# Channels of Q and K permuted within a block of 128, so that a store's outer dimension is 16 and not 8

### What is the reference?

```python
b, s, d = x.shape                        # 2, 1024, 512
q = (x @ wq).reshape(b, s, H, HD)        # H = 32, HD = 16
k = (x @ wk).reshape(b, s, H, HD)
v = (x @ wv).reshape(b, s, H, HD)
q = _apply_rotary(q, cos, sin)           # pairs (2i, 2i+1) of a head's channels
k = _apply_rotary(k, cos, sin)
scores = jnp.einsum('bqhd,bkhd->bhqk', q, k) * scale
scores = jnp.where(causal[None, None], scores, jnp.finfo(scores.dtype).min)
probs = jax.nn.softmax(scores, axis=-1)
out = jnp.einsum('bhqk,bkhd->bqhd', probs, v).reshape(b, s, d)
return out @ wo
```

### Which lines change?

Within a block of 128 channels the order was head first: channel d of head h on partition 16 h + d. It is now channel first: partition 8 d + h. The weights `wq` and `wk` are permuted on the host, and so are the tables of sine and cosine, the signs, and the mask that picks a head for `q_diag`. The two channels of a rotary pair lie 8 lanes apart, not 1. The destination of each store is written with the channel as its outer dimension (16) and the head as the next (8); its bytes and their places in HBM are as before. Apart from that, the low part of the last block of the attention's output, which VectorE computes, has a semaphore of its own, `last_low`.

```diff
-        inverted, att_high, att_low = sem("inverted"), sem("att_high"), sem("att_low")
+        inverted, att_high, att_low, last_low = (sem(n) for n in ("inverted", "att_high", "att_low", "last_low"))
...
                 for slot in ((0, 2) if kind == "K" else (0, 1)):
-                    sp.dma_start(dst[:, slot], high_of(kind, d, c).bitcast(F32)).then_inc(done, 16)
+                    sp.dma_start(dst[:, slot].rearrange("h d t -> d h t"), high_of(kind, d, c).bitcast(F32)).then_inc(done, 16)
                 sp.wait_ge(low_ready, r + 1)
-                sp.dma_start(dst[:, 1 if kind == "K" else 2], low[:, r % 2, 0:n].bitcast(F32)).then_inc(low_stored[r % 2], 16)
+                sp.dma_start(dst[:, 1 if kind == "K" else 2].rearrange("h d t -> d h t"), low[:, r % 2, 0:n].bitcast(F32)).then_inc(
+                    low_stored[r % 2], 16)
...
-            swap = [lane ^ 1 for lane in range(32)]
+            swap = [lane ^ HPT for lane in range(32)]
...
-                nc.vector.tensor_tensor(at_hl[:, 1, d, cols], att[:, d, cols], at_hl[:, 0, d, cols].bitcast(F32), ALU.subtract).then_inc(att_low, 1)
+                nc.vector.tensor_tensor(at_hl[:, 1, d, cols], att[:, d, cols], at_hl[:, 0, d, cols].bitcast(F32), ALU.subtract).then_inc(last_low, 1)
...
-                        pe.wait_ge((att_high, att_low)[a], turn)
+                        if a == 1 and d == KT - 1:
+                            pe.wait_ge(last_low, turn - d)
+                        else:
+                            pe.wait_ge((att_high, att_low)[a], turn)
...
-    pair = (np.arange(P) % HD) // 2
-    sign = np.where(np.arange(P) % 2 == 0, -1.0, 1.0).astype(np.float32)
+    pair = np.arange(P) // HPT // 2
+    sign = np.where(np.arange(P) // HPT % 2 == 0, -1.0, 1.0).astype(np.float32)
...
-    consts[np.arange(P), C_HEAD + np.arange(P) // HD] = 1.0
+    consts[np.arange(P), C_HEAD + np.arange(P) % HPT] = 1.0
...
+    def within_head_first(w):
+
+        return np.ascontiguousarray(np.asarray(w).reshape(D, KT, HPT, HD).transpose(0, 1, 3, 2).reshape(D, D))
+
     shared = {
-        "wq": np.ascontiguousarray(L0_attn_wq), "wk": np.ascontiguousarray(L0_attn_wk),
+        "wq": within_head_first(L0_attn_wq), "wk": within_head_first(L0_attn_wk),
```

### Where does the old version spend its time?

How to read it: one execution, slowest core, us unless ns; L and a number is a source line. 1 busy time by engine, 2 the same in 40 slices (tenths; PEclk the granted TensorE clock), 3 DMA queues, 4 the chain that set the end, 5 groups by cost and what they waited for, 6 DMA issues and landing times.

```text
span 188.2 us, 3538 instructions; the slowest of 8 cores (186.1 to 188.2 us)
## 1 busy us (share of the span) xinstructions
PE 167.4 (89%) x1311; PEld 121.9 (65%) x1311; DVE 124.8 (66%) x252; ACT 95.5 (51%) x208; POOL 73.8 (39%) x78
## 2 busy tenths in 40 slices
PE   6435999999999899999979979999899899997692
PEld 2125888867666677767857657767576566875471
DVE  6389487788886553177969967988468440067853
ACT  2065764624543752283447574787893566541110
POOL 8558586466775020004644200078270073002430
PEclk9975699999999999999999999999999999999999
DMA  4999931544846553172343849996549600000002
GB/s 135 213 299 355 318 131 35 190 147 143 240 144 176 186 151 65 13 212 69 87 144 123 240 120 229 362 180 176 202 105 228 143 3 0 0 3 0 0 0 111
DMA packets 15744, 26.72 MB, mean 142 GB/s; under 512 B 1648, under 2 KB 7408, under 8 KB 15728
## 3 DMA queue, kind: packets, MB, share of 16 engines
q1 hardware_dynamic: 15728, 26.51, 49.9%
HBM read 18.11 MB, written 8.39 MB: 141 GB/s over the span
## 4 chain that ended last, share of the span: by engine, by line
PE 74%; DMA 9%; DVE 8%; ACT 3%; issue 3%; SPq 1%; DVEq 0%; ACTq 0%
PE ps L948 28%; PE ps L1026 11%; PE ps L1000 11%; PE ps L1059 9%; DMA v_all<-x 5%; DMA query_stack<-q_parts 4%; PE ps L1086 3%; PE ps L1074 3%; PE ps L1034 2%; PE ps L1003 2%; PE ps L957 1%; ACT q_diag L652 1%; DVE small L745 1%; DVE xT L760 1%; PE ps L1104 1%
## 5 line engine op out<-in xcount | busy, mean ns | idle before, releaser
L672 ACT ACTIVATE probs<-ps 128x384 f32<-128x384 f32 (+3 forms) x88 | 42.9, 522 | 33.1 <-PE ps L1034 23.5
L802 DVE TENSOR_REDUCE max_parts<-ps 128x1 f32<-128x512 f32 x64 | 36.1, 584 | 17.5 <-PE ps L1000 8.9
L1000 PE MATMUL ps<-k_high,q_diag 128*128 128x512 f32 (+2 forms) x96 | 35.2, 401 | 3.4 <-issue 2.7
L948 PE MATMUL ps<-xT,w_hl 128*128 128x512 f32 (+1 forms) x144 | 35.0, 378 | 0.8 <-ACT v_all L661 0.8
L1026 PE MATMUL ps<-query_stack,key_stack 128*128 128x512 f32 (+7 forms) x128 | 34.8, 351 | 0.8 <-DMA query_stack<-q_parts 0.8
L948 PEld LDWEIGHTS ps<-xT,w_hl 128*128 128x128 f32 x144 | 24.2, 196 | 4.1 <-issue 0.9
L948 PE MATMUL ps<-w_hl,xT 128*128 128x512 f32 x96 | 26.2, 402 | 0.0
L1000 PEld LDWEIGHTS ps<-k_high,q_diag 128*128 128x128 f32 x96 | 18.3, 193 | 10.0 <-issue 4.6
L1026 PEld LDWEIGHTS ps<-query_stack,key_stack 128*128 128x128 f32 x128 | 22.5, 195 | 2.9 <-DMA query_stack<-q_parts 0.9
L550 POOL TENSOR_TENSOR rot<-rot,tables 128x512 f32<-128x512 f32 (+1 forms) x9 | 11.6, 1293 | 32.1 <-DVE swapped L769 32.0
L1059 PE MATMUL ps<-probs,v_all 128*32 128x96 f32 (+7 forms) x512 | 20.7, 291 | 0.0
(11 more groups left out here) (100 smaller groups left out, 237.0 us busy)
## 6 DMA issues: line engine op xcount, KB each, us to landing
key_stack<-k_parts SPq DMA_DIRECT2D x8, 768.0 KB, 5.4
k_parts<-k_high SPq DMA_DIRECT2D x16, 256.0 KB
v_all<-x SPq DMA_DIRECT2D x4, 512.0 KB, 8.4
k_parts<-low SPq DMA_DIRECT2D x8, 256.0 KB
query_stack<-q_parts SPq DMA_DIRECT2D x16, 96.0 KB, 6.0
probs<-wv SPq DMA_DIRECT2D x1, 1024.0 KB, 12.5
q_parts<-q_high SPq DMA_DIRECT2D x8, 128.0 KB
raw_end<-wo SPq DMA_DIRECT2D x1, 1024.0 KB, 8.8
```

Of the source, the lines that this page charges most:

```text
L672: nc.scalar.activation(probs_of[b % 2][:, probs_at(u):probs_at(u) + cols], score_bank(g, u)[:, 0:cols], ACT.Exp, scale=SCALE).then_inc(exp ...
L802: nc.vector.tensor_reduce(max_parts[:, i - NB // 2, a:a + 1], src, AX.X, ALU.max).then_inc(max_read, 1)
L948: done = mm(out_ap, stationary(a), moving(b), start=first and p == 0, stop=last_of_group and p == 2)
L1000: last = mm(bank, q_diag[:, g % 2, i].rearrange("p h q -> p (h q)"), k_high[:, g // 2 % 2, a * CHUNK:a * CHUNK + n], start=True, stop=not ...
```

### How long did it take before?

| what | value |
| --- | --- |
| time, median of 3 runs | 191.38 us |
| time of the profiled execution | 189.98 us |
| its span, slowest core (core 1) | 188.2 us |
| spans of the eight cores | 186.1 to 188.2 us |
| PE busy | 167.4 us, 89% of the span |
| DVE busy | 124.8 us, 66% |
| ACT busy | 95.5 us, 51% |
| POOL busy | 73.8 us, 39% |
| chain that ended last | PE 74%, DMA 9%, DVE 8%, ACT 3%, issue 3% |
| in it, `DMA query_stack<-q_parts` | 4% of the span |
| `k_parts<-k_high`, stores | x16, 256.0 KB each |
| `k_parts<-low`, stores | x8, 256.0 KB each |
| `key_stack<-k_parts`, loads | x8, 768.0 KB each, 5.4 us to landing |
| `query_stack<-q_parts`, loads | x16, 96.0 KB each, 6.0 us to landing |

### What did the forecast say?

TensorE was taken to bound the middle of the kernel, with stores and loads mattering only where a matmul waits. Terms of -0.8 us and perhaps -0.1 us, about 0.9 us off 191.4 us, gave 190.5 us, range 188.6 to 192.2 us.

### What happened to the run time?

The kernel now needs 0.79% less time.

The changed kernel takes 189.48 us (median of 20 runs), the kernel before beside it 191.67 us (median of 20 runs, 189.6 to 194.82). The ratio is 0.9921, 95% interval 0.9896 to 0.9947, so the gain is clear of the noise and under 2%.

The account below looks back on a forecast made before the run.

Parts of the forecast that it names:

- A store to land in about half the time: All stores: same bytes and 2 KB rows on all sixteen DMA engines instead of about half, so about half the landing time.
- the loads of the stacks to start about 2.7 us earlier: SyncE's queue, 133.30 to 138.78 us: the 5.5 us for the store's landing halves, so loads start about 2.7 us earlier.
- -0.8 us from this wait: TensorE's 0.81 us idle before its matmul at 146.98 us disappears; the rest of the earlier start meets a busy TensorE.
- -0.1 us elsewhere: Outside that wait: perhaps 0.1 us saved, by estimate, because the earlier loads come well ahead of their matmuls.
- faster stores taking turns from the weights for the end: Where DMA is busiest: end weights load later, ScalarE splits later, TensorE is delayed; some 2 us more, 193.4 us.
- Eight engines for an outer dimension of 8: Stores before the change: DMA busy 0.47 and 0.48 at 130 to 136 GB/s, about half of sixteen engines.

### Why was the prediction right, and where its steps were not?

**The main cause.** The gain is one wait of TensorE near 147 us, for the loads of group 6's stacks, which lie behind the stores of K of block 3. The wait varies with the execution and the core. In one trace of the kernel before it was 0.81 us on the slowest core, and the clock stayed at 1.00. In another it was 1.70 us, and the granted clock then was 0.50 until some time after 153 us; that core ended 3.0 us later than the slowest one of the first trace, though the matmul behind the wait started at the same time in both (146.98 and 146.99 us). Of 38 executions of the kernel before, all 19 that took 192.56 us or more have a slowest core with a mean clock of 0.952 to 0.956, and none of the 12 up to 191.37 us has (0.960 to 0.973). With the wide stores the first of the loads starts 1.9 us sooner in the mean of the cores, no core waits, and 19 of 20 executions end between 188.83 and 190.38 us (the other took 210.68 us) instead of 189.6 to 194.82 us. With the narrow stores kept and nine unrelated loads moved behind the loads in question, the wait was gone too, and the kernel took 189.54 us, 0.9897 of the kernel before, against 189.48 us and 0.9921 for the changed one: the gain belongs to the wait, and the width is one way to be rid of it.

**Time and direction.** Forecast were 190.5 us (188.6 to 192.2), 0.9 us less, within 2%; measured were 189.48 us and 1.5 us less by the ratio, 2.2 us by the medians. The stretch, the wait and the sign were right by their reasons. The size was not, and that it stayed inside the range is partly luck: two steps of the sum were off.

**A store to land in about half the time, the loads of the stacks to start about 2.7 us earlier: missed.** The forecast took the 5.5 us between the end of the last store's issue and the first load for the landing of one store, and halved them. In the mean of the eight cores they are 5.5 us before and 5.7 us after; nothing was halved. The windows of just this time, on the slowest core, first before and then after (the last two figures are the DMA share and GB/s):

```profile
133.30:138.78 5.48, 4.92 (x56) 3.69 (x55) 2.95 (x6) 5.48 (x14) 3.44 (x4) 1.00 0.42 164
...
131.53:137.84 6.31, 5.74 (x87) 4.09 (x86) 3.43 (x7) 4.78 (x12) 2.80 (x3) 1.00 0.68 169
```

Time and rate multiplied give 0.90 and 1.07 MB: not one store of 256 KB but three to four, which the queue has issued and the engines have not moved yet. It is so on all cores (0.82 to 1.01 MB before, 0.77 to 1.08 MB after). And the rate over this time hardly rose with the width, from 161 to 167 GB/s in the mean of the cores. With each store of block 3 made as two of half the size, 0.45 to 0.63 MB remained, again three to five transfers, and they took 3.6 us.

The loads did start sooner, at 136.3 us and not at 138.2 us in the mean, because the last store was issued sooner (issue ended at 130.6 and not at 132.6 us). On the slowest cores the queue issued the last two high parts in 2.82 us and the low part in 1.20 us before, in 1.96 and 0.66 us after. The width is not needed for that: with narrow stores and nothing of the nine loads ahead of them these issues took 1.23 and 0.78 us. From 131 to 135 us the engines went from 0.52 to 1.06 busy and from 196 to 245 GB/s, so the traffic did end sooner, but it ended unevenly. The windows of the slowest core after:

```profile
135.00:136.00 1.00, 0.91 (x7) 0.67 (x7) 0.40 (x2) 1.00 (x3) 0.05 (x1) 1.00 0.51 182
136.00:137.00 1.00, 1.00 (x36) 0.82 (x35) 0.73 (x1) 1.00 (x3) 1.00 (x1) 1.00 0.07 23
137.00:137.80 0.80, 0.80 (x5) 0.71 (x6) 0.80 (x2) 0.80 (x2) 0.80 (x2) 1.00 0.02 8
```

The last bytes move until 137.2 us. For 1.3 us before that the share is 0.06, about what one engine of sixteen would give (an estimate, 1/16), and the load at 137.84 us comes only behind that rest. This core is the worst of the eight: from the last time that the share is 0.15 to the load pass 2.0 us on it (read in steps of 0.2 us), 1.2 us in the mean of the cores after and 0.9 us before.

**"-0.8 us from this wait": mis-sized.** The 0.81 us was the wait of one core in one execution of 189.98 us, among the quickest of 20 that reached 194.82 us, and it was taken off a median of 191.4 us. The second trace had 1.70 us on one core, 0.84, 0.33 and 0.18 us on three others, and the clock's fall on top. What a wait costs is not its length either. The slowest core of the first trace has a span of 188.2 us, and without any wait the slowest core has 187.7 us (wide stores) or 187.6 us (nine loads moved): the 0.81 us cost about 0.5 us, as another core then ends last. With the 1.70 us the span is 191.2 us: 3.5 us more than without a wait, about seven times as much for a wait twice as long. The scatter of the kernel before, 189.6 to 192.12 us in the three runs known at that time, was the sign of it that the forecast didn't use.

**"-0.1 us elsewhere", because the earlier loads come well ahead of their matmuls: right as far as can be seen.** With narrow stores in blocks 0 to 2 and wide ones in block 3 the kernel took 189.41 us.

**The other side, faster stores taking turns from the weights for the end: half true.** In the profiled cores the load of `wo` took 9.8 us to landing and not 8.8 us, that of `b_stack` 14.4 us and not 13.1 us. No cost for TensorE can be seen: it is busy throughout from 138.7 to 147 us, and the chains that ended last in the two traces are 0.4 us apart at 153 us and at their ends.

**Eight engines for an outer dimension of 8.** The forecast read this from two stretches of one core, and the first of them, 52 to 56 us, doesn't show it: with narrow stores it had a share from 0.41 to 0.76, depending on the core and the run. The second does, 94.5 to 98 us with 0.48 to 0.51 on all cores, and best of all 131 to 135 us: 0.51 to 0.53 on all cores before, 1.06 on the slowest with the wide stores. The Trainium skill, "DMA: Bandwidth & Descriptors", section "Why a DMA increments its semaphore by 16 and not by 1", gives the rule: the slowest dimension of both access patterns sets how many of the 16 engines take part, "the largest k ≤ 16 that divides both". The trace agrees. A destination written as 8 x 2 x 8 rows, in which the 8 and the 2 step evenly, ran at a share of 0.92 from 131 to 135 us, like one of 16.

**Open.** With everything of the change but the outer dimension, the kernel took 190.45 us (ratio 0.9942 [0.9887, 0.9998]), with waits on several cores and 3 executions of 10 over 192 us: the wait is back, but perhaps not all of the time. Ten runs don't settle whether another part of the change has a small share. The reverse of the experiment with the nine loads, wide stores with the loads of group 6 made late again, was not run.

### What carries over to other kernels?

Read a short wait of TensorE behind a load together with the scatter of the runs. If the load arrives just in time, its jitter goes straight into the time of the slowest core, and a longer wait can take the clock with it: a wait of 0.81 us cost about 0.5 us of the kernel's time, one of 1.70 us about 3.5 us, of which 3.0 us came behind it at the lower clock. Before making such a transfer faster, look at what stands ahead of it in the queue: moving nine loads that weren't urgent gave the same 189.5 us as a new layout of Q and K. And before taking the time from an issue to the next waiting instruction for the landing of one transfer, multiply it by the rate: here 5.5 us at 164 GB/s were three to four stores.

### What did the runs show of the hardware that was not expected?

- An idle time of 1.70 us in front of a matmul, with TensorE busy for all of the 10 us before it (135 to 145.06 us), was followed by a granted clock of 0.50 (1.2 GHz) from about 147 until some time after 153 us; idle times of 0.84 and 0.81 us on other cores were followed by 1.00. Why the one and not the other is not shown beyond their lengths.
- Between the end of the last store's issue and the first load that waits for the stores, three to five transfers are moved, whether they are of 256 KB on eight engines (0.82 to 1.01 MB), of 256 KB on sixteen (0.77 to 1.08 MB) or of 128 KB on eight (0.45 to 0.63 MB). So it takes 5.5, 5.7 and 3.6 us, in the mean of eight cores.
- Twice the share of busy engines gave a quarter more bytes (0.52 and 196 GB/s, then 1.06 and 245 GB/s, 131 to 135 us), and on one core 1.3 us with a share of 0.06 and 22 GB/s (135.9 to 137.2 us) stood between the bulk of the stores and the next load. No run tells why.
